# Seven buffers for routed output rows, and a tile's two accumulating transfers issued together

### Which function is being tuned?

```python
# x: (8, 4096, 1024) float32; 16 heads, 16 experts, 4 per token, 2 shared experts, F = 1024
xn = layernorm(x)
topk_idx, tw = route(xn)             # 4 experts of 16 and their weights, per token
combine = (one_hot(topk_idx, 16) * tw[..., None]).sum(1)
h = einsum('td,edf->etf', xn, gate_w)
u = einsum('td,edf->etf', xn, up_w)
y = einsum('etf,efd->etd', silu(h) * u, down_w)
routed = einsum('etd,te->td', y, combine)
shared = silu(xn @ sh_gate_w) * (xn @ sh_up_w) @ sh_down_w
out = x + attention(xn) + routed + shared
```

### What was edited?

The row buffers `yr` become seven: three as before and four over `msb`, which is read last before the tile loop. The function that issues additions takes a tile instead of a half: it waits until both additions of the tile before have landed, and then issues the two of its tile, each as soon as its rows are scaled. So that the two halves of a tile can be in flight together, the spare rows become 256, with the padding slots of either half pointing to 128 of their own.

```diff
-    out = nc.dram_tensor("out", [T + P, D], F32, kind="ExternalOutput").ap()
+    out = nc.dram_tensor("out", [T + MT, D], F32, kind="ExternalOutput").ap()
...
+    c32[:, 179] = np.arange(P) + T + P + 1
...
-        pnum, pnum1, ptrash = k32[:, 176:177], k32[:, 177:178], k32[:, 178:179]
+        pnum, pnum1, ptrash = k32[:, 176:177], k32[:, 177:178], [k32[:, 178:179], k32[:, 179:180]]
...
-        yr = [cf(WORK + 2 * XB + 16 * KB + 4 * KB * i, D) for i in range(3)]
+
+        yr = [cf(WORK + 2 * XB + 16 * KB + 4 * KB * i, D) for i in range(3)] + [cf(4 * KB * i, D) for i in range(4)]
...
-                s.dma_start(out[T:T + P, :], x[0:P, :]).then_inc(s_trash, 16)
+                s.dma_start(out[T:T + MT, :], x[0:MT, :]).then_inc(s_trash, 16)
...
-                def add(m):
-
-                    i = 2 * tile_at(m // 2) + m % 2
-                    g.wait_ge(s_ya, m + 1)
-                    g.wait_ge(s_yv, m + 1)
-                    if m >= 1:
-                        g.wait_ge(s_add[(m - 1) % NYR], 16 * adds((m - 1) % NYR, m))
-                    g.indirect_dma_start(
-                        out=out, out_offset=bass.IndirectOffsetOnAxis(ap=sidx[:, i:i + 1], axis=0),
-                        in_=yr[m % NYR], in_offset=None, bounds_check=last_out, oob_is_err=True,
-                        compute_op=ALU.add).then_inc(s_add[m % NYR], 16)
+                def add(j):
+
+                    if j >= 1:
+                        for m in (2 * j - 2, 2 * j - 1):
+                            g.wait_ge(s_add[m % NYR], 16 * adds(m % NYR, m + 1))
+                    for m in (2 * j, 2 * j + 1):
+                        i = 2 * tile_at(j) + m % 2
+                        g.wait_ge(s_ya, m + 1)
+                        g.wait_ge(s_yv, m + 1)
+                        g.indirect_dma_start(
+                            out=out, out_offset=bass.IndirectOffsetOnAxis(ap=sidx[:, i:i + 1], axis=0),
+                            in_=yr[m % NYR], in_offset=None, bounds_check=last_out, oob_is_err=True,
+                            compute_op=ALU.add).then_inc(s_add[m % NYR], 16)
...
-                    add(2 * j)
-                    add(2 * j + 1)
+                    add(j)
...
-                v.tensor_scalar(r_pad, r_tok, 0.0, ptrash, ALU.is_equal, ALU.mult)
+                for a in range(2):
+                    half = lambda ap: ap.rearrange("p (j a) -> p a j", a=2)[:, a, :]
+                    v.tensor_scalar(half(r_pad), half(r_tok), 0.0, ptrash[a], ALU.is_equal, ALU.mult)
```

More of the change, by code:

```diff
@@ L303, in pool @@
             def pool(g):
-                last_row, last_token, last_out = g.to_reg(NEXP * P - 1), g.to_reg(T - 1), g.to_reg(T + P - 1)
+                last_row, last_token, last_out = g.to_reg(NEXP * P - 1), g.to_reg(T - 1), g.to_reg(T + MT - 1)
                 g.dma_start(rws, rwT).then_inc(s_rw, 16)
```

### What does the profiler show before the change?

One profiled execution on the slowest core, in us unless ns is written; L12 is line 12 of the kernel. 1 busy time (PEld: TensorE's weight loads), 2 busy tenths in 40 slices (PEclk: granted clock), 3 DMA queues, 4 the chain that ended last, 5 costly groups with the idle time before them and its releaser, 6 DMA issues.

```text
span 3033.8 us, 48980 instructions; the slowest of 8 cores (2954.3 to 3033.8 us)
## 1 busy us (share of the span) xinstructions
PE 2722.2 (90%) x18950; PEld 1785.0 (59%) x18950; DVE 776.8 (26%) x1676; ACT 662.3 (22%) x1206; POOL 669.0 (22%) x584
## 2 busy tenths in 40 slices
PE   2588999999999989995999859996799999997997
PEld 1343444444444457763777637774577777765775
DVE  2454112223221112221222212221222222222222
ACT  2532111122111112221222212221122222221221
POOL 0000000000000014331433314332333334323331
PEclk9889999999999999997999979998899999998999
DMA  8859444334437684379434884368644774477443
GB/s 190 249 164 160 93 109 104 95 79 98 104 95 134 117 224 78 71 144 190 87 77 71 146 189 87 75 93 197 132 82 92 126 141 84 72 143 145 81 67 62
DMA packets 97920, 360.56 MB, mean 119 GB/s; under 512 B 40208, under 2 KB 40464, under 8 KB 87184
## 3 DMA queue, kind: packets, MB, share of 16 engines
q0 software_dynamic: 72384, 280.91, 49.7%
q1 hardware_dynamic: 25312, 76.52, 8.1%
HBM read 1022.90 MB, written 150.73 MB: 387 GB/s over the span
## 4 chain that ended last, share of the span: by engine, by line
PE 75%; DMA 19%; issue 2%; POOL 1%; ACT 1%; SPq 1%; DVE 1%; DVEq 0%; POOLq 0%; ACTq 0%
PE pheap L602 30%; PE pheap L621 15%; PE pheap L539 15%; DMA out<-heap 14%; PE pheap L557 10%; DMA heap<-x 5%; PE pheap L584 2%; PE pheap L409 1%; PE pheap L473 1%; PE pheap L514 1%; PE pheap L523 1%; POOL heap L394 1%; SPq L260 0%; ACT heap L632 0%; DMA heap<-down_d,heap 0%
## 5 line engine op out<-in xcount | busy, mean ns | idle before, releaser
L602 PE MATMUL pheap<-heap 128*128 128x256 bf16 x10112 | 1146.0, 276 | 166.5 <-DVE heap L840 161.7
L602 PEld LDWEIGHTS pheap<-heap 128*128 128x128 bf16 x10112 | 1001.5, 99 | 314.9 <-issue 169.9
L621 PE MATMUL pheap<-heap 128*128 128x512 bf16 x2528 | 560.3, 380 | 6.7 <-DMA heap<-down_d,heap 6.7
L840 DVE TENSOR_TENSOR heap<-pheap,heap 128x256 bf16<-128x256 f32 x632 | 267.3, 425 | 855.2 <-ACT heap L723 855.2
L539 PE MATMUL pheap<-heap 128*128 128x512 bf16 x2048 | 447.8, 379 | 0.0
L352 POOL DMA_INDIRECT out<-heap x158 | 251.3, 1591 | 815.8 <-DMA out<-heap 711.3
L723 ACT ACTIVATE heap<-pheap 128x256 bf16<-128x256 f32 x632 | 241.5, 384 | 852.2 <-PE pheap L602 852.2
L621 PEld LDWEIGHTS pheap<-heap 128*128 128x128 bf16 x2528 | 244.5, 98 | 287.8 <-issue 9.2
L539 PEld LDWEIGHTS pheap<-heap 128*128 128x128 bf16 x2048 | 200.2, 98 | 237.3
L557 PE MATMUL pheap<-heap 128*128 128x512 bf16 x1536 | 332.8, 379 | 0.0
L850 DVE TENSOR_SCALAR heap<-pheap,heap 128x512 f32<-128x512 f32 x158 | 118.7, 751 | 586.6 <-PE pheap L621 368.2
(11 more groups left out here) (132 smaller groups left out, 1002.5 us busy)
## 6 DMA issues: line engine op xcount, KB each, us to landing
heap<-x SPq DMA_DIRECT2D x64, 512.0 KB, 5.9
down_d<-downw POOLq DMA_DIRECT2D x16, 2048.0 KB, 17.3
out<-heap SPq DMA_DIRECT2D x32, 512.0 KB, 2.9
xn_d<-heap SPq DMA_DIRECT2D x33, 256.0 KB, 5.8
xt_d<-heap SPq DMA_DIRECT2D x8, 1024.0 KB, 8.2
heap<-xt_d SPq DMA_DIRECT2D x8, 1024.0 KB, 8.7
heap<-shg POOLq DMA_DIRECT2D x2, 2048.0 KB, 24.6
heap<-shu POOLq DMA_DIRECT2D x2, 2048.0 KB, 28.7
```

Source lines behind the costliest of these rows:

```text
L602: mm = t.matmul(bank(ft % 2, MT, MT * i), ww[:, c * FF + ft * P:c * FF + (ft + 1) * P], xT[j % 2][:, c * MT:(c + 1) * MT], start=(c == 0), ...
L621: mm = t.matmul(bank(b + half), gp[j % 2][:, f * MT + a * P:f * MT + (a + 1) * P], wd[:, f * D + half * 512:f * D + half * 512 + 512], sta ...
L840: TT(gp[j % 2][:, ft * MT:(ft + 1) * MT], bank(ft % 2, MT, MT), gf[n % 2][:, 0:MT], ALU.mult).then_inc(s_gp, 1)
```

### What were the times without the change?

| | |
|---|---|
| time of three runs | 3053.16, 3083.2, 3263.07 us (median 3083.2) |
| the profiled execution | 3035.33 us, span 3033.8 us on the slowest core (core 7) |
| spans of the 8 cores | 2954.3 to 3033.8 us |
| PE busy | 2722.2 us (90%) |
| DVE, ACT, POOL busy | 776.8, 662.3, 669.0 us |
| GpSimd's DMA queue (q0) | 280.91 MB, 49.7% of 16 engines' span |
| chain that ended last | PE 75%, DMA out<-heap 14% |
| tile loop | begins near 1097 us |

### Faster or slower?

The edit saved 2.7% of the run time.

The kernel with the change takes 2967.1 us (median; 2965.3 to 3113.55 over four runs) against 3068.18 us before (median; 3044.46 to 3263.07 over four runs), and the ratio is 0.973 with a 95% interval of 0.9694 to 0.9766: 2.7% faster. By the same measure the change takes 2963.9 us in the series in which it was timed. The traces that follow are of one execution each, 3035.33 and 2968.65 us, 2.2% apart.

A forecast was written before the change was run, and what follows sets the result against it. TensorE was taken to bound the tile loop, stopping 161.7 us where output rows queue behind weights; 44 + 36 + 5 = 85 us off about 3060 us was forecast as 2978 us, range 2925 to 3045 us.

The forecast's parts named there:

- seven buffers cover the long transfers: Tile loop, row buffers: seven cover three and a half tiles, about 76 us, more than a 33 us transfer, removing the wait.
- the queue stays full in a cluster and the tokens then come late: Three clusters of expert changes: gathered tokens some 30 us late against 43.6 us of stops; three times 12 us, 36 us won.
- four single stops of 11 us would go: Tile loop, four single long transfers at expert changes: the whole stop of about 11 us goes at each, 44 us.
- the end would be 5 us shorter: End of the program: the last two transfers of output rows overlap, which gives about 5 us.
- The sum: Whole kernel: 44 us at single stops, 36 us in clusters and 5 us at the end, 85 us or 2.8%.
- GpSimd's freedom to go on: Tile loop: the change also lets GpSimd go on sooner to the next weights; no size of its own given.
- The way it might have ended otherwise: Tokens behind weights cost as much in clusters, concurrent accumulating transfers slow each other: about 3075 us; chance of within 2%: 0.33.

### Why was the prediction right?

**The main cause.** TensorE stopped at changes of expert, because a weight set in GpSimd's DMA queue holds up whatever is queued behind it. On core 7, the slowest, these stops fell from 161.7 us (13, all at row buffers) to 101.9 us (10, all at gathered tokens), and 59.8 us of the 66.8 us by which that core's span fell are these. It took both parts of the change: the joint issue of a tile's two additions with three row buffers left 134.0 us of stops at the row buffers and was 1.0% faster; seven row buffers with additions one after the other left 145.9 us of stops, all at the tokens, and were 0.2% faster (0.1 to 0.8% over three executions; both by the slowest of cores 4 to 7); together they were 2.6% faster by that measure, and 2.7% by the slowest of all cores. With the weights never changed, and nothing else done, there were no stops at row buffers at all, and the kernel took 2861.47 us.

- **That seven buffers cover the long transfers: right.** The prediction set three and a half tiles of 21.8 us against transfers of 30 to 33 us. No stop at a row buffer was left on core 7.
- **That the queue stays full in a cluster and the tokens then come late: right, and the sum of the size too.** It forecast some 30 us of stops in place of 43.6 us in each of three clusters (three changes of expert in adjacent tiles), 36 us won. Before, the clusters cost 42.3, 45.5 and 43.6 us; after, 33.8, 32.9 and 26.2 us: 38.5 us won. That the sum fits so well is luck in part: 12 us were forecast for each cluster, and 8.5, 12.6 and 17.4 us were won; and the forecast went by 39 us for a weight set, where the sets of the last cluster came 37.6 and 34.5 us apart. With the tokens asked for a place earlier in the queue, TensorE on core 7 waited 46.9 us for weights instead of 101.9 us for tokens, so 55 us of what the change left hung on the order in the queue; whether the rest is its throughput or GpSimd's waits behind additions is not shown.
- **That four single stops of 11 us would go, 44 us: mis-sized.** The 11 us were those of the first stop of one cluster. The four were 3.05, 5.05, 6.18 and 16.0 us, 30.3 us in all, and one stop of 8.95 us stayed at the place of the last: 21.3 us won. The timeline of TensorE before, at the four:

```profile
2374.51 13.47 PE L602 MATMUL pheap<-heap 128*128 128x256 bf16 x96 [3.05 <-DVE heap L840]
...
2491.42 13.05 PE L602 MATMUL pheap<-heap 128*128 128x256 bf16 x96 [5.05 <-DVE heap L840]
...
2717.91 12.46 PE L602 MATMUL pheap<-heap 128*128 128x256 bf16 x96 [6.18 <-DVE heap L840]
...
2779.44 12.42 PE L602 MATMUL pheap<-heap 128*128 128x256 bf16 x96 [16.00 <-DVE heap L840]
```

  The forecast's own numbers said it: 161.7 us of stops less three clusters of 43.6 us leave 30.9 us for the four, not 44 us. A stop should have been read at each place, not carried over from another. That single stops go was right: on core 4, where 13 of the 15 stops were single ones of 1.7 to 7.9 us, 77.8 us of stops became 11.6 us.
- **That the end would be 5 us shorter: mis-sized.** The last addition is issued 1.7 us after the last matmul ends instead of 5.3 us, but the program ends 14.1 us after that issue instead of 12.0 us. 1.5 us were won.
- **What the sum left out.** The three groups of matmuls in the tile loop were busy 1789.8 us before and 1780.5 us after, 9.3 us less. Shorter stops are not the reason: with seven row buffers alone, and 145.9 us of stops, they took the same 1780.5 us, and with the joint issue alone, where TensorE still stopped inside the gate and up group, 1787.8 us. What the two cheaper kernels share is that TensorE stops ahead of the turning of tokens and no longer inside that group; why this is cheaper is not shown. Over the cluster the granted clock was 0.85 of full speed before (2020 to 2160 us) and 0.92 after (2000 to 2150 us), both between the two levels of 1.2 and 2.4 GHz; before the cluster's stops it had been 1.00 (2000 to 2057 us), and with them 0.80 (2057 to 2152 us).
- **The sum.** 85 us were forecast; core 7's span fell by 66.8 us: 59.8 us of stops, 9.3 us of matmul time and 1.5 us at the end, less some 4 us spread over small waits. The timed median, 2967.1 us against the forecast 2978 us, agrees better than the terms do, and that is luck in part: two terms were too large by 26 us together, and 9.3 us were not foreseen.
- **What it did not see.** It treated GpSimd's freedom to go on, and to ask for tokens and weights while an addition is in flight, as an aside. Without it the buffers' stops come back at the tokens almost whole, 145.9 of 161.7 us.
- **The way it might have ended otherwise** had two halves. That the tokens would cost as much in the clusters as the row buffers had came true for 92.9 of 131.4 us. That accumulating transfers in flight together slow each other until nothing is won did not happen: the joint issue alone was 1.0% faster, not slower.

That weights, tokens and additions share one queue is what the page of the profile shows: queue q0, software_dynamic, holds 280.91 MB of the 361.08 MB, and additions land behind weights in each cluster. The Trainium skill, "DMA: Bandwidth & Descriptors", section "SWDGE vs HWDGE vs iDMA", says that only one queue is allocated for transfers that GpSimd issues, and that accumulating and type-changing transfers can only be issued there; the trace agrees, with all its software_dynamic packets in q0. The same page, section "Two DMAs through the same engine are not ordered", says that only a completion semaphore orders two transfers, which is why the two halves of a tile, now in flight together, were given spare rows of their own; no run here shows what happens without that.

### What carries over to other kernels?

When several kinds of transfer share one queue, a long one delays all behind it (here additions needed 30 to 33 us instead of 6 to 7); in this kernel more buffers for the kind that was seen waiting moved the wait to the next kind (145.9 of 161.7 us came back) until the issuing engine also stopped standing on each completion. So ask of each kind how long after the long transfer it is issued and when it is needed, and of the queue how much time it needs in all against the compute that hides it. Size the stops one by one: here the single ones held 30 us, not the 44 us that one sample gave.

### What did the runs show of the hardware?

The weight sets of one cluster came through the queue 39.1 and 41.1 us apart before, 37.6 and 34.5 us after (by the ends of the long transfers in the chain), against 21.8 us of matmuls for a tile. The DMA engines were also kept fuller: from 2000 to 2140 us their share was 0.84 before, 0.87 with the seven buffers alone, 0.92 with the joint issue alone and 0.95 with both. Stretches of the cluster, before and after (us, PE busy, PEld, DVE, ACT, POOL, granted clock, DMA share, GB/s); before:

```profile
2057.00:2152.00 95.00, 51.55 (x387) 37.92 (x385) 12.96 (x31) 11.72 (x25) 17.32 (x15) 0.80 0.87 199
```

and after:

```profile
2017.00:2057.00 40.00, 35.45 (x308) 28.69 (x307) 9.40 (x22) 8.74 (x20) 11.83 (x10) 1.00 1.01 206
2057.00:2110.00 53.00, 42.09 (x302) 29.96 (x300) 10.69 (x25) 9.53 (x19) 13.57 (x13) 0.87 1.01 228
```

The share rises from 0.87 to 1.01, the whole of what this view counts. The rate at that share is not fixed, 206 and 228 GB/s here, so the share alone does not say that no more could be moved. A short stop also cost more than its own time: the down group right after the 4.55 us stop took 8.60 us instead of 7.07 us.
